# A block-triangular solve as a pipeline of 32 staggered chains

### What does this kernel compute?

```python
def step(S, inp):                       # S: [B, 8, 32, 32], one step per token
    q_t, k_t, v_t, w_t, beta_t, g_t = inp
    Sw = einsum('bhdm,bhm->bhd', S, w_t)
    S = S - beta_t * einsum('bhd,bhm->bhdm', Sw, w_t)
    S = S + einsum('bhd,bhm->bhdm', k_t, v_t)
    res = einsum('bhgd,bhdm->bhgm', q_t * scale, S) * exp(g_t)
    return S, res
h = h + scan(step).out @ Wo.T
```

### What does the change do?

A chain is one half r of one sequence, and there are 32. In slot i, token block c of chain i - 2c is solved, so that up to four blocks, of four chains, share a slot. `sk` holds the right sides laid out for it, `xs` is a 128 x 128 matrix for each head with the four inverses on its diagonal, and one product per head solves all four blocks. The products with earlier blocks have 128 rows of `lo`; the rows that don't belong are zeroed by GpSimd. The remainder of chain n runs in slots n + 7 to n + 10.

```diff
+    CHAINS = 2 * B
+    SLOTS_ = CHAINS + 2 * (NC - 1)
+    RING, LIVE, PART = 4, 8, 4
-        lo = s.sb("a1s_lo", [EARLY, 2, 2, PER, T])
-        xs = s.sb("a1s_xs", [T, 2, NH, CK])
-        rr = s.sb("a1s_rr", [T, 2, PER * DH])
+        lo = s.sb("a1s_lo", [T, LIVE, PER, T])
+        uu = s.sb("a1s_uu", [T, LIVE, PER * DH])
+        xs = s.sb("a1s_xs", [T, RING, PER, T])
+        sk = s.sb("a1s_sk", [T, B + NC - 1, 2, PER * DH])
+        rr = s.sb("a1s_rr", [T, PER * DH])
...
+        def blocks(i):
+            return [c for c in range(NC) if 0 <= i - 2 * c < CHAINS]
 sync:
-                    sp.dma_start(xs[:, n % 2], inv_dram[NH * n:NH * n + NH].rearrange("p t c -> t p c")
-                                 ).then_inc(x_in[n % 2], 16)
+                def inverses(i):
+                    for c in blocks(i):
+                        first = PER * (i - 2 * c)
+                        sp.dma_start(xs[block_of(c), i % RING, :, block_of(c)],
+                                     inv_dram[first:first + PER, block_of(c)].rearrange("p t c -> t p c")
+                                     ).then_inc(x_in[i % RING], 16)
+                sp.wait_ge(xs_zero, 1)
+                for i in range(RING):
+                    inverses(i)
+                sp.wait_ge(edges, 1)
+                for part in range(B // PART):
+                    skewed(part)
+                for i in range(RING, SLOTS_):
+                    sp.wait_ge(x_ps, i - RING + 1)
+                    inverses(i)
 gpsimd:
+                g.memset(sk[:, 0:NC - 1], 0.0)
+                g.memset(sk[:, B:B + NC - 1], 0.0).then_inc(edges, 1)
+                g.memset(lo[:, 0:2], 0.0)
+                g.memset(lo[:, 2:LIVE], 0.0).then_inc(lo_zero, 1)
+                for n in range(CHAINS):
+                    g.wait_ge(l_copied, n + 1)
+                    rows = lo[0:EARLY, n % LIVE, :, CK:T]
+                    g.affine_select(out=rows, in_=rows, compare_op=ALU.is_gt, fill=0.0, base=CK,
+                                    pattern=[[0, PER], [CK, NC - 1], [0, CK]], channel_multiplier=-1).then_inc(l_ready, 1)
 vector:
+                def right_sides(i):
...
+                    nc.vector.tensor_tensor(rr[:], p_c[:, i % 2, 0], sk[:, i // 2, i % 2], ALU.add).then_inc(rr_ready, 1)
...
+                nc.vector.memset(xs[:], 0.0).then_inc(xs_zero, 1)
+                nc.vector.memset(p_c[:, :, 0], 0.0)
+                nc.vector.memset(uu[:], 0.0).then_inc(uu_zero, 1)
+                v.wait_ge(uu_zero, 1)
+                for i in range(CHAINS + 9):
+                    if i < SLOTS_:
+                        right_sides(i)
+                    if i >= 10 and i % 2 == 0:
+                        finish((i - 10) // 2)
+                    if 0 <= i - 8 < CHAINS:
+                        outputs(i - 8)
+                    if 0 <= i - 7 < CHAINS:
+                        mask(i - 7)
 scalar:
+                def solved(i):
+                    act.wait_ge(x_ps, i + 1)
+                    for c in reversed(blocks(i)):
+                        last = nc.scalar.activation(uu[block_of(c), (i - 2 * c) % LIVE], p_c[block_of(c), i % 2, 1],
+                                                    ACT.Copy)
+                    last.then_inc(uu_ready, 1)
+                act.wait_ge(lo_zero, 1)
+                act.wait_ge(uu_zero, 1)
+                for i in range(CHAINS + 7):
+                    if 0 <= i - 7:
+                        turned(i - 7)
+                    if i < CHAINS:
+                        low(i)
+                    if i < SLOTS_:
+                        solved(i)
 tensor:
+                def earlier(i):
+                    pe.wait_ge(uu_ready, i - 1)
+                    if i - 2 < CHAINS:
+                        pe.wait_ge(l_ready, i - 1)
+                    for j in range(PER):
+                        for c in blocks(i):
+                            if c:
+                                n = (i - 2 * c) % LIVE
+                                last = nc.tensor.matmul(p_c[block_of(c), i % 2, 0, DH * j:DH * j + DH],
+                                                        lo[:, n, j, block_of(c)], uu[:, n, DH * j:DH * j + DH],
+                                                        start=True, stop=True)
+                    last.then_inc(e_ps, 1)
+                def solve(i):
+                    pe.wait_ge(x_in[i % RING], 16 * loads_through(i))
+                    pe.wait_ge(rr_ready, i + 1)
...
+                    for j in range(PER):
+                        last = nc.tensor.matmul(p_c[:, i % 2, 1, DH * j:DH * j + DH], xs[:, i % RING, j],
+                                                rr[:, DH * j:DH * j + DH], start=True, stop=True)
+                    last.then_inc(x_ps, 1)
+                def turn(n):
+                    pe.wait_ge(uu_ready, n + 7)
...
+                def values(n):
+                    pe.wait_ge(cm_ready, n + 1)
+                    if n + 1 < CHAINS:
+                        pe.wait_ge(ut_ready, n + 2)
...
+                def queries(n):
+                    pe.wait_ge(ut_ready, n + 1)
+                    if n + 7 < CHAINS:
+                        pe.wait_ge(l_copied, n + 8)
...
+                for i in range(CHAINS + 9):
+                    if 2 <= i < SLOTS_:
+                        earlier(i)
+                    if 0 <= i - 7 < CHAINS:
+                        turn(i - 7)
+                    if i >= 10 and i % 2 == 0:
+                        project((i - 10) // 2)
+                    if i < CHAINS:
+                        low(i)
+                    if 0 <= i - 8 < CHAINS:
+                        values(i - 8)
+                    if 0 <= i - 7 < CHAINS:
+                        queries(i - 7)
+                    if i < SLOTS_:
+                        solve(i)
```

More of the change, by code:

```diff
@@ L1625, in solve_and_attend @@
     EARLY = T - CK
+    CHAINS = 2 * B
+    SLOTS_ = CHAINS + 2 * (NC - 1)
+    RING, LIVE, PART = 4, 8, 4
     with Space(nc) as s:
-        lo = s.sb("a1s_lo", [EARLY, 2, 2, PER, T])
-        xs = s.sb("a1s_xs", [T, 2, NH, CK])
-        rr = s.sb("a1s_rr", [T, 2, PER * DH])
-        uu = s.sb("a1s_uu", [T, 2, 2, PER * DH])
+        lo = s.sb("a1s_lo", [T, LIVE, PER, T])
[3 more added lines that the diff above has]
+        rr = s.sb("a1s_rr", [T, PER * DH])
         ut = s.sb("a1s_ut", [T, 2, T])
@@ L1637, in solve_and_attend, with loads_through @@
         p_h = s.ps("a1s_p_h", [T, 4, T])
[L1638 to L1642, removed]
+        edges, xs_zero, lo_zero, uu_zero, l_ps, l_copied, l_ready, e_ps, rr_ready, x_ps, uu_ready, ut_ps, ut_ready, c_ps, \
+            cm_ready, v_ps, ot_ready, h_ps, h_done = (s.sem("a1s_" + n) for n in (
+                "edges", "xs_zero", "lo_zero", "uu_zero", "l_ps", "l_copied", "l_ready", "e_ps", "rr_ready", "x_ps",
+                "uu_ready", "ut_ps", "ut_ready", "c_ps", "cm_ready", "v_ps", "ot_ready", "h_ps", "h_done"))
+        x_in = [s.sem(f"a1s_x_in{p}") for p in range(RING)]
+        sk_in = [s.sem(f"a1s_sk_in{p}") for p in range(B // PART)]
         def block_of(c):
             return slice(CK * c, CK * c + CK)
+        def blocks(i):
+            return [c for c in range(NC) if 0 <= i - 2 * c < CHAINS]
+        def loads_through(i):
+            return sum(len(blocks(k)) for k in range(i % RING, i + 1, RING))
         with nc.Block() as block:
@@ L1649, in _, with skewed @@
             def _(sp):
-                for n in range(B):
-                    if n >= 2:
-                        sp.wait_ge(x_ps[1], NC * (n - 1))
-                    sp.dma_start(xs[:, n % 2], inv_dram[NH * n:NH * n + NH].rearrange("p t c -> t p c")
-                                 ).then_inc(x_in[n % 2], 16)
+                def skewed(part):
+                    for c in range(NC):
+                        sp.dma_start(sk[block_of(c), PART * part + c:PART * part + c + PART],
+                                     kv[block_of(c), PART * part:PART * part + PART, 0].rearrange(
+                                         "p b (r n) -> p b r n", r=2)).then_inc(sk_in[part], 16)
@@ new lines, in _ @@
+                for part in range(B // PART):
[3 more added lines that the diff above has]
+                    inverses(i)
+            @block.gpsimd
+            def _(g):
+                g.memset(sk[:, 0:NC - 1], 0.0)
[7 more added lines that the diff above has]
+                                    pattern=[[0, PER], [CK, NC - 1], [0, CK]], channel_multiplier=-1).then_inc(l_ready, 1)
@@ L1656, in _ @@
             @block.vector
             def _(v):
[L1658 to L1671, removed]
+                def right_sides(i):
+                    if i < 2:
+                        part = 0
+                        v.wait_ge(sk_in[0], 16 * NC)
+                        if i:
+                            v.wait_ge(x_ps, i)
+                    else:
+                        v.wait_ge(e_ps, i - 1)
+                        part = min(i // 2, B - 1) // PART
```

(113 more changed lines are left out.)

### Where does the old version spend its time?

One profiled execution on the slowest core, in us unless ns is written; L12 is line 12 of the kernel. 1 busy time (PEld: TensorE's weight loads), 2 busy tenths in 40 slices (PEclk: granted clock), 3 DMA queues, 4 the chain that ended last, 5 costly groups with the idle time before them and its releaser, 6 DMA issues. The chain is left out here.

```text
span 1645.9 us, 29346 instructions
## 1 busy us (share of the span) xinstructions
PE 957.6 (58%) x9380; PEld 750.3 (46%) x9381; DVE 855.2 (52%) x3037; ACT 475.9 (29%) x1486; POOL 538.6 (33%) x596
## 2 busy tenths in 40 slices
PE   0398646747792699992380423436523599996221
PEld 0266545624682588872250422325421377774111
DVE  3766345345399333335533366355569567775332
ACT  0222323423372222221030021211110378884000
POOL 4222204233461000000356203520000477774774
PEclk9999867868696555555595555657755699998555
DMA  6000001110300200005131121275015144443112
GB/s 173 0 0 1 0 26 43 43 34 21 86 4 1 65 15 12 12 7 147 61 98 42 42 65 28 67 218 160 8 44 91 52 130 132 132 135 85 53 51 61
DMA packets 131256, 100.61 MB, mean 61 GB/s; under 512 B 32576, under 2 KB 117441, under 8 KB 130881
## 3 DMA queue, kind: packets, MB, share of 16 engines
q1 hardware_dynamic: 115008, 66.08, 14.7%
q0 software_dynamic: 16128, 32.99, 7.6%
HBM read 72.82 MB, written 26.21 MB: 60 GB/s over the span
## 5 line engine op out<-in xcount | busy, mean ns | idle before, releaser
L1104 POOL DMA_INDIRECT L_ffn_c_og<-L_ffn_o_dram,L_ffn_dest x160 | 152.4, 953 | 118.6 <-PEq L1095 54.8
L2677 POOL DMA_INDIRECT L_ffn_x_xg<-L_ffn_xn_dram,L_ffn_who x160 | 153.0, 956 | 99.7 <-POOLq L2509 51.2
L768 POOL IOTA L_ffn_sort_iota_e<- 128x8 f32 (+1 forms) x3 | 0.4, 144 | 367.3 <-POOLq L1860 266.0
L2700 PE MATMUL L_ffn_x_p_h<-L_ffn_wgu,L_ffn_x_xgt 128*128 x320 | 101.9, 443 | 0.0
L2804 DVE SCALAR_TENSOR_TENSOR L_ffn_x_hid<-L_ffn_x_sg,L_ffn_x_gate,L_ffn_x_p_h 128x128 f32<-128x128 f32 x160 | 55.6, 347 | 55.2 <-ACT L_ffn_x_sg L2757 53.9
L1133 DVE TENSOR_TENSOR h<-h,L_ffn_c_og 128x128 f32 x96 | 28.3, 294 | 83.4 <-DMA L_ffn_c_og<-L_ffn_o_dram,L_ffn_dest 83.2
L991 POOL DMA_INDIRECT L_ffn_x_xg<-L_ffn_xn_dram,L_ffn_who x48 | 46.3, 964 | 58.7 <-POOLq L987 36.4
L1660 DVE TENSOR_TENSOR a1s_rr<-a1s_p_c,a_kv 32x128 f32<-32x128 f32 x96 | 27.0, 290 | 72.1 <-PE a1s_p_c L1748 67.5
L1707 ACT ACTIVATE a1s_uu<-a1s_p_c 32x128 f32<-32x128 f32 x128 | 32.7, 266 | 103.6 <-PE a1s_p_c L1765 103.3
L2700 PEld LDWEIGHTS L_ffn_x_p_h<-L_ffn_wgu,L_ffn_x_xgt 128*128 128x128 f32 x320 | 55.7, 194 | 13.4 <-issue 0.8
L2752 ACT ACTIVATE L_ffn_x_xgt<-L_ffn_x_p_t 128x128 f32<-128x128 f32 x160 | 32.0, 293 | 95.5 <-PE L_ffn_x_p_t L2693 95.5
(11 more groups left out here) (523 smaller groups left out, 2710.0 us busy)
## 6 DMA issues: line engine op xcount, KB each, us to landing
L_ffn_o_dram<-L_ffn_x_ob SPq DMA_DIRECT2D x104, 128.0 KB, 1.8
L_ffn_wgu<-in_L_ffn_Wg SPq DMA_DIRECT2D x1, 5120.0 KB, 18.1
L_ffn_wgu<-in_L_ffn_Wu SPq DMA_DIRECT2D x1, 5120.0 KB, 32.2
L_ffn_xn_dram<-L_ffn_xn SPq DMA_DIRECT2D x4, 1024.0 KB, 5.7
L_ffn_wd<-in_L_ffn_Wd SPq DMA_DIRECT2D x4, 1024.0 KB
L_ffn_x_xg<-L_ffn_xn_dram,L_ffn_who POOLq DMA_INDIRECT x248, 2.6
L_ffn_w2a<-in_L_ffn_W SPq DMA_DIRECT2D x5, 512.0 KB, 11.0
L_ffn_c_og<-L_ffn_o_dram,L_ffn_dest POOLq DMA_INDIRECT x160, 2.5
```

Of the source, the lines that this page charges most:

```text
L1104: g.indirect_dma_start(out=og[:, u, r, :], out_offset=None, in_=o_dram, in_offset=bass.IndirectOffsetOnAxis(ap=dest_c[:, n:n + 1], axis=0) ...
L2677: g.indirect_dma_start(out=xg[:, t % DEEP, u, :], out_offset=None, in_=xn_dram, in_offset=bass.IndirectOffsetOnAxis(ap=route.who[:, U * t ...
L2700: nc.tensor.matmul(p_h[u][:, 0:2 * H], xgt[:, t % 2, u, :], wgu[:, expert(pe, experts, t, u)].rearrange("c e n -> c (e n)"), start=True, s ...
```

### What were the times without the change?

| what | value |
|---|---|
| time, median of 3 runs | 1648.2 us (1647.15 to 1650.27) |
| the profiled execution | 1647.93 us |
| its span in the trace | 1645.9 us |
| mean granted TensorE clock | 0.698 |
| first product of the stage (L1737) to its last addition (L1675) | 546.26 to 741.56 us |
| 538 to 742 us: TensorE / VectorE / ScalarE / GpSimd busy | 186.61 / 61.88 / 51.71 / 0.00 us |
| 538 to 742 us: granted TensorE clock | 0.50 |

### Did it help?

The kernel now needs 1.5% more time.

The kernel became slower by 1.5%: 1671.72 us (median of 4 runs, 1669.72 to 1673.51) against 1649.24 us before in the same session, a ratio of 1.0149 with a 95% interval of 1.0129 to 1.0170. The profiled execution took 1669.72 us, its span is 1668.0 us. Between the stage's first product and its last addition lie 214.93 us (547.75 to 762.68) where there were 195.30 before: 19.6 of the 22.1 us by which the span grew. The stage began 1.5 us later, and the program behind it differs by 1.0 us.

The account below looks back on a forecast made before the run. The prediction took TensorE at the half clock as the bound: 34 us gained, less 14 and 4, gives 16 us net; a 40% chance of about 65 us at full clock put the forecast between, at 1622 us (range 1584 to 1644).

Parts of the forecast that it names:

- The stage is on the path to the end, bound by TensorE at the half clock: Whole stage: its gain or loss moves the program's end; TensorE is busy 11.70 of 12 us at clock 0.50.
- The solving group was put at 1.1 us: Eight records with 128*128 weights and 32 columns per slot: likely 1.1 us, replacing solving products of 2.1 us a chain.
- the forecast's own bounds (0.5 to 2.1 us): Range estimated for the added group of 8 solving records with 128*128 weights and 32 columns.
- The slot of 4.9 us, a gain of 34 us: Full slot: 4.5 us of TensorE plus 0.4 us of waits, against 5.95 us a chain, over 32 chains.
- values and queries together: Products for values and queries in a full slot, taken as 0.55 and 0.6 us.
- the lower blocks and the transpose: Full slot: products for the lower blocks taken as 0.5 us, the transpose as 0.35 us.
- half the projection: Half a projection in each full slot, taken as 0.5 us of TensorE.
- The earlier-block products with the wait behind them: Full slot: 24 records with 128*32 weights about 0.9 us, plus 0.4 us of waits on ScalarE's copies.
- Six more slots 14 us, the start 4 us: Pipeline cost: filling and draining about 14 us; memsets and 22 small transfers before the first solve about 4 us.
- A 40% chance that the clock rises to 1.00, worth 65 us: TensorE's clock rises for part of the stage; copies then bound a slot at some 3.4 us; gain about 65 us; 40%.
- The other side named in the forecast: Waits through copy, mask and transpose don't overlap at half clock: slot 6.1 us, fill and drain 18 us, 1670 us; slower 0.11.

### Why was the prediction wrong?

Forecast were 1622 us and a faster kernel at 0.82. The measured time is 1671.7 us. The main cause is one term: the block-diagonal product's 128-wide weights. Its eight records take 1.85 us in each full slot; with the same products split into 32-wide weights the next group starts after 0.45 us and the kernel takes 1620.5 us, 51 us less than the changed kernel (46 of them in the stage) and 27 us less than the kernel before. Of the 50 us between forecast and measurement, 24 are this term (32 times 0.75 us), about 10 the share given to a faster clock, and 9 smaller terms of the slot.

**The stage is on the path to the end, bound by TensorE at the half clock: right.** 19.6 of the 22.1 us of the span lie inside the stage.

**The solving group was put at 1.1 us: this step failed.** It was scaled from four projection records with 128 columns (1.06 us, 265 ns each) by assuming that 32 columns take about half of that. The whole group took 1.85 us, 230 ns a record, because the time goes into the 128-wide weights: eight router records took 1.85 us with 8 columns, 1.89 with 32. That row stood in the trace of the kernel before, in the same shape as the new product, and the forecast's own bounds (0.5 to 2.1 us) said that a better row was needed. The products that it replaced took 1.99 us a chain, near the 2.1 of the forecast, so the trade brought 0.14 us where 1.0 was expected. The Trainium skill, in "TensorE: Matmul & The Clock Gate", section "LDWEIGHTS (loading the stationary operand)", says that loading weights takes a time that goes by their columns and not by their rows. The runs agree as far as rows go: 32x32 and 128x32 weights give the same slots, 4.33 and 5.18 us. By the formula in that section of the Trainium skill 128 columns take 107 ns, an estimate; records with such weights start 213 ns apart in this case, twice that, and the measurement decides.

**The slot of 4.9 us, a gain of 34 us: it was 5.94 us, a gain of nothing.** The solving group is 0.75 us of the excess. The rest is small terms, most of which erred the same way: values and queries together 1.46 us where 1.15 was taken (0.3), the lower blocks and the transpose 0.14 more, half the projection 0.07 less. The earlier-block products with the wait behind them were right as a sum, 1.26 us against 1.3, with other parts: the records took 0.65 us, not 0.9, and the wait 0.62, not 0.4. Sharing the copies between two engines removed most of that wait. The stage fell by 13.7 us and the median time by 19.6, to 1652.1 us, so the wait had its price too, but the kernel stayed 0.3% slower than before.

**Six more slots 14 us, the start 4 us: nearly right.** Filling and draining cost 12.2 us, the start 7.5. With the slot at 5.94 us these 19.7 us are the whole loss in the stage. The start was put 3.5 us too low: the first solving product waited for a copy of right sides queued behind the memsets and six other transfers, as this timeline of the changed kernel shows. (Of the 22 transfers that the forecast counted, only ten were queued ahead of it or part of it.)

```profile
548.21 1.76 DVE L1718 MEMSET a1s_xs<- 128x2048 f32 x1 [7.28 <-PEq L1480]
...
550.01 2.70 SPq L1663 DMA_DIRECT2D a1s_xs<-a_inv_dram  x6
...
552.75 10.45 SPq L1656 DMA_DIRECT2D a1s_sk<-a_kv  x16
...
557.37 0.29 DVE L1702 TENSOR_TENSOR a1s_rr<-a1s_p_c,a1s_sk 128x128 f32<-128x128 f32 x1 [5.95 <-DMA a1s_sk<-a_kv]
```

**A 40% chance that the clock rises to 1.00, worth 65 us: it didn't.** TensorE's granted clock was 0.50 in the whole stage, so this branch pulled the forecast down by about 10 us without effect. When the clock did rise, in a kernel with the products split into 32-wide weights and ordered block by block, a slot took 4.10 us and not the 3.4 of the forecast: the wait for the four copies was 0.95 us there, 0.77 at the half clock.

**The other side named in the forecast was 1670 us by waits that don't overlap.** The time came out there by luck, for another reason: waits were 0.62 us a slot, and three times as much was the product itself.

### What carries over to other kernels?

Packing four small products into one block-diagonal product saves instructions, not time, when its weights are wide and its data narrow: here eight records with 128*128 weights took 1.85 us whether 8 or 32 columns went through, and 32 records with 128x32 weights, each product going to another 32 columns of the array than the one before it, took 0.45. Before a forecast scales a row to another shape, look through the whole trace for that very shape; another stage may use it already. And a pipeline's fill and drain are paid in full even if the steady slot gains nothing, so the sum needs the steady slot first.

### What did the runs show of the hardware that was not expected?

The order of independent products matters, more than the width of their weights. These are the distances from start to start at the half clock. Records with 128-wide weights are 213 ns apart. Records with 32-wide weights, all into the same 32 columns of the array (one column group), are mostly 53 to 54 ns apart in the kernel before, a quarter of that; 32 of them one after the other would take 1.7 us (an estimate), as long as eight wide ones, so narrow weights alone gain nothing. With the column group changing at each product, four records start within 20 ns and the next four mostly 53 to 54 ns after the first four: 14 ns a record, and the whole group of 32 is over in 0.45 us. With eight records in a row into one column group they are 36 ns apart on average (1.12 us for 31 intervals); which of them overlapped there is not shown.

Busy time alone didn't tell the clock. The kernel before kept TensorE busy for 11.70 of 12 us at 0.50; with narrow weights and changing columns it was busy 9.47 of 12 us, also at 0.50, but 4.38 us of the stage's last 6.87 at 0.98; with the same products ordered by block it was busy 9.18 of 10.86 us at 0.50 in one stretch and 11.55 of 16.38 us at 1.00 in another. What made the clock rise there was not tried and stays open.
